# Attention with gated experts: the output projection in a bank of its own, and a new order of the vector engine's list

**Profile.** The page is one execution under the profiler, slowest core; times in us unless marked ns, Lnnn a source line. Parts: engine busy times, 40 slices in busy tenths (PEclk is TensorE's granted clock), DMA queues, the critical chain, the costliest instruction groups (busy, mean ns, idle before and its releaser), DMA issues.

```text
span 623.0 us, 17900 instructions
## 1 busy us (share of the span) xinstructions
PE 559.6 (90%) x5099; PEld 492.2 (79%) x5100; DVE 455.4 (73%) x1400; ACT 432.0 (69%) x1630; POOL 272.4 (44%) x573
## 2 busy tenths in 40 slices
PE   2898999999999999999999999999767999999991
PEld 2777888898988889898888989889655887778870
DVE  3688888887787878778787877877763666666676
ACT  2587778788787878778787877888743656555550
POOL 4146532425353342534334253432335664557762
PEclk9999999999999999999999999999987999999996
DMA  7050000000010100001000020000002332253486
GB/s 223 18 166 4 19 1 29 10 27 27 9 35 4 30 25 9 25 9 34 4 30 25 9 60 10 17 9 10 27 27 66 87 86 73 73 137 95 124 279 186
DMA packets 41197, 33.31 MB, mean 53 GB/s; under 512 B 5304, under 2 KB 37184, under 8 KB 41152
## 3 DMA queue, kind: packets, MB, share of 16 engines
q1 hardware_dynamic: 30864, 17.43, 10.8%
q0 software_dynamic: 4608, 9.51, 4.6%
q10 hardware_dynamic: 5680, 5.84, 3.0%
HBM read 19.03 MB, written 13.73 MB: 53 GB/s over the span
## 4 chain that ended last, share of the span: by engine, by line
PE 31%; DVE 23%; issue 22%; POOL 10%; ACT 7%; DMA 3%; POOLq 1%; SPq 1%; DVEq 1%; ACTq 0%
PE pj L1140 5%; DVE p_buf L1396 4%; PE pj L947 4%; ACT p_buf L720 3%; DVE neg_maxa L1385 3%; DVE xn L1193 2%; POOL rs L519 2%; DVE neg_maxb L1385 2%; PE sb L908 2%; PE sa L908 2%; POOL sorted_rows L607 2%; DVE rows L1203 2%; PE pj L908 2%; PE m L1115 2%; DVE qkT L1283 2%
## 5 line engine op out<-in xcount | busy, mean ns | idle before, releaser
L720 ACT ACTIVATE p_buf<-sa,neg_maxa 128x128 f32<-128x128 f32 x256 | 94.7, 397 | 59.8 <-DVE neg_maxa L1385 59.8
L666 POOL DMA_INDIRECT results<-p_buf,places x80 | 77.8, 973 | 49.5 <-issue 26.8
L720 ACT ACTIVATE p_buf<-sb,neg_maxb 128x128 f32<-128x128 f32 x256 | 95.7, 397 | 0.0
L730 ACT COPY pT_buf<-m 128x512 f32<-128x512 f32 x128 | 75.6, 590 | 21.1 <-PE m L1009 21.1
L1009 PE MATMUL m<-ident,p_buf 128*128 128x128 f32 x512 | 79.2, 278 | 7.5 <-DVE lg L1216 6.9
L607 POOL DMA_INDIRECT sorted_rows<-rows,slot x64 | 67.5, 1055 | 31.7 <-issue 18.2
L947 PEld LDWEIGHTS pj<-woT,oT 128*128 128x128 f32 x512 | 59.6, 191 | 25.4 <-ACT v L703 23.4
L947 PE MATMUL pj<-woT,oT 128*128 128x128 f32 x512 | 65.6, 281 | 12.2 <-ACT v L703 10.3
L1009 PEld LDWEIGHTS m<-ident,p_buf 128*128 128x128 f32 x512 | 59.8, 147 | 11.2 <-DVE lg L1216 9.4
L996 PE MATMUL sa<-qkT 64*128 64x128 f32 x512 | 67.0, 280 | 1.0 <-DVE qkT L1283 0.8
L996 PE MATMUL sb<-qkT 64*128 64x128 f32 x512 | 67.3, 280 | 0.0
(11 more groups left out here) (200 smaller groups left out, 1643.8 us busy)
## 6 DMA issues: line engine op xcount, KB each, us to landing
xt<-sorted_rows SPq DMA_DIRECT2D x64, 65.0 KB, 1.9
qkT<-results ACTq DMA_DIRECT2D x7, 512.0 KB, 4.4
x_in<-in_x SPq DMA_DIRECT2D x16, 128.0 KB, 2.2
c_in<-in_ctx SPq DMA_DIRECT2D x16, 128.0 KB, 2.3
out<-qkT ACTq DMA_DIRECT2D x8, 256.0 KB, 2.5
results<-p_buf,places POOLq DMA_INDIRECT x80
sorted_rows<-pad_rows SPq DMA_DIRECT2D x2, 520.0 KB, 5.4
sorted_rows<-pad_rows SPq DMA_DIRECT2D x16, 65.0 KB
```

Of the source, the lines that this page charges most:

```text
L666: nc.gpsimd.indirect_dma_start(results, bass.IndirectOffsetOnAxis(places[:, r:r + 1], axis=0), y[:, r, :], None)\
L720: op = nc.scalar.activation(p_buf[:, c, place, i * P:(i + 1) * P], s_ps[o][c][:, i * P:(i + 1) * P], ACT.Exp, bias=neg_max[c][:, o, i:i + ...
L730: nc.scalar.copy(pT_buf[:, o, c, :], m_ps[c][:, :]).then_inc(probsT_ready[c], 1)
```

**Old kernel.**

- time, median of 3: 623.73 us (623.5 to 625.26)
- the profiled execution, its time: 624.86 us
- the profiled execution, its span: 623.0 us
- TensorE busy: 559.6 us, 90%
- VectorE busy: 455.4 us, 73%
- ScalarE busy: 432.0 us, 69%
- GpSimd busy: 272.4 us, 44%
- TensorE busy from 60 to 440 us: 363.7 of 380 us
- TensorE busy from 440 to 480 us: 28.3 of 40 us, granted clock 0.74 in the second half

**Reference program.**

```python
scaling = 1.0 / math.sqrt(D_HIDDEN)
qh = (query @ Wq.T).reshape(b, q, N_HEAD, D_HIDDEN) * scaling     # query = layernorm(x)
kh = (key @ Wk.T).reshape(b, k, N_HEAD, D_HIDDEN)                 # key = value = ctx
vh = (value @ Wv.T).reshape(b, k, N_HEAD, D_HIDDEN)
attn = jax.nn.softmax(jnp.einsum('bqhd,bkhd->bhqk', qh, kh), axis=-1)
out = jnp.einsum('bhqk,bkhd->bqhd', attn, vh).reshape(b, q, N_HEAD * D_HIDDEN)
x = x + jnp.tanh(g_xattn[0]) * (out @ Wo.T + bo)
...
xt = layernorm(x).reshape(-1, D)
topk_vals, topk_idx = jax.lax.top_k(xt @ router_w.T, 2)
g = jax.nn.sigmoid(topk_vals); g = g / (g.sum(axis=-1, keepdims=True) + 1e-10)
for e in range(E):                                                # E = 8
    ge = jnp.sum(jnp.where(topk_idx == e, g, 0), axis=-1)
    h = jax.nn.silu(xt @ w_gate[e]) * (xt @ w_up[e])
    out = out + ge[:, None] * (h @ w_down[e])
x = x + jnp.tanh(g_ffn[0]) * out
```

**Patch.** The output projection (`WO`) is no longer a fill in the `pj` banks: it goes to `m_ps[0]`, one of the two banks in which probabilities are turned and values are summed, and it follows slot G (`output`). The turn of the normalized rows (`X2`) becomes a fill at the step's end, and the logits go to the same `pj` bank, one step later, between the first two turns of probabilities. The two `m` banks change places. ScalarE moves the attention's values one exponential sooner. VectorE's list has another order: maxima are found between moves, the normalization of rows and of x and the gates stand elsewhere. In the last body the parts of the plan, the gates and the ranks are put at other places, both batches of unit 13 are scattered in its third step, and some of the late batches' logits and gates move into the first tiles. The diff, cut:

```diff
 def fills_at(j, first, last):
-    if q == 1 and not (first and us == 0 or last and us == BU - 1):
+    if q == 1 and not (first and us == 0 or last):
         slots["E"].append(("RK", 0, us - 1))
-    if last and j == 1:
-        slots["E"].append(("CT", 0, 0))
...
-    slots["H"].append(("WO", 0, j))
-    if last and j == STEPS - 1:
+    if last and q == 1:
         slots["H"].append(("RK", 0, us - 1))
+    if last and j == 1:
+        slots["H"].append(("CT", 0, 0))
+    if not (first and j == 0):
+        slots["H"].append(("X2", 0, j - 1))
...
-        gu_ps, xt_ps, ht_ps, y_ps = s_ps[0], m_ps[0], [m_ps[1], s_ps[1][0]], pj
+        gu_ps, xt_ps, ht_ps, y_ps = s_ps[0], m_ps[1], [m_ps[0], s_ps[1][0]], pj
...
 # GpSimd, a step
-                    if not bd.first:
+                    if bd.last and j == 2:
+                        for b in range(UB):
+                            scatter_batch(us, b)
+                    elif not bd.first and not (bd.last and j == 3):
                         scatter_batch(us, q)
...
 # ScalarE, a step
                     run("E")
-                    exp_new(0, 3)
+                    exp_new(0, 2)
                     move_values(n, 0)
-                    exp_new(3, 5)
+                    exp_new(2, 4)
                     move_values(n, 1)
                     run("F")
-                    exp_new(5, 8)
+                    exp_new(4, 6)
                     if q == 1 and not (bd.first and us == 0):
                         gate_exps(bd.unit(us - 1), (us + 1) % BU)
-                    if not early:
-                        move_x2(n - 1, m_ps[0])
-                    exp_new(8, 10)
                     run("G")
-                    exp_new(10, HELD)
+                    exp_new(6, 16 if bd.last and j == 1 else HELD)
+                    if not (early or bd.last and j == STEPS - 1):
+                        move_x2(bd.find("X2", 0, j))
...
 # TensorE, a step
                     for o in range(OB):
                         for c in range(2):
-                            if o == 0 and not (bd.first and j < 2):
-                                pe.wait_ge(logits_moved if c else x2T_ready, n - 1)
+                            if (o, c) == (0, 1) and not early:
+                                if not (bd.first and j == 1):
+                                    logits(n - 2, bd.find("X2", 0, j - 1))
+                                pe.wait_ge(out_moved, n)
                             turn_probs(n, j, o, c)
                             run("ABCD"[2 * o + c])
...
                     run("F")
-                    ends = bd.last and j + AHEAD >= STEPS
-                    if not (early or ends):
-                        pe.wait_ge(oT_ready, OB * n + 1)
-                        turn_x2(n - 1, (j - 1) % BB, m_ps[0])
                     run("G")
-                    run("H")
-                    if ends:
-                        turn_x2(n - 1, (j - 1) % BB, m_ps[0])
-                    if not early:
-                        logits(n - 1, m_ps[1])
+                    output(n)
+                    for name, part, ref, f in bd.slot(j, "H"):
+                        if not (bd.last and j == STEPS - 1 and name == "X2"):
+                            fill(name, part, ref, f, bd)
...
+            def output(b):
+                pe.wait_ge(oT_ready, OB * (b + 1))
+                for o in range(OB):
+                    for i in range(4):
+                        mm = nc.tensor.matmul(m_ps[0][:, 0:P], oT[:, o, i * P:(i + 1) * P], woT[:, 4 * o + i, :],
+                                              start=o == 0 and i == 0, stop=o == OB - 1 and i == 3)
+                mm.then_inc(out_done, 1)
...
 # VectorE, a step
+                    ends = bd.last and j + AHEAD >= STEPS
                     if first:
                         stats_x(2, 0, 32)
                     else:
-                        add_attention(bd.batch(j - 1), bd.find("WO", 0, j - 1))
+                        add_attention(bd.batch(j - 1))
+                    if not first:
+                        stats_x2(bd.batch(j - 1))
+                    if ends:
+                        normalize_next(0)
+                    if bd.last and j == 2:
+                        gate_unit(bd.unit(us - 2), us)
+                        count_tiles(0)
                     if not (bd.first and j < 2):
-                        move_logits(n - 2, (j - 2) % BB, m_ps[1])
-                    run("A")
-                    if not first:
-                        stats_x2(bd.batch(j - 1), bd.find("WO", 0, j - 1))
-                    if q == 0 and not bd.first:
-                        gate_unit(bd.unit(us - 2), us)
+                        move_logits(n - 2, (j - 2) % BB, bd.find("X2", 0, j - 1))
                     if q == 1 and not (bd.first and us == 0):
-                        select(bd.unit(us - 1), (us + 1) % BU)
+                        select(bd.unit(us - 1), (us + 1) % BU, [bd.find("X2", 0, j - k) for k in (2, 1)])
+                    if q == 0 and not (first or bd.last):
+                        norm_x(bd.unit(us + 2), us)
                     run("B")
                     if q == 1 and not (bd.last or bd.ending and us == 1):
                         stats_x(bd.unit(us + 3), (us + 1) % BU, 16 * ((us + 3) // 2 + 1) + 16 * bd.it)
-                    run("C")
+                    if q == 0 and not bd.first and not (bd.last and j == 2):
+                        gate_unit(bd.unit(us - 2), us)
                     if first:
                         norm_x(2, 0)
+                    run("D")
+                    if not ends:
+                        for c in range(2):
+                            find_max(n + AHEAD, 0, c)
+                    run("E")
+                    if not ends:
+                        for c in range(2):
+                            find_max(n + AHEAD, 1, c)
+                    if bd.last and j == 3:
+                        find_first_rows(0)
                     if not first:
                         norm_x2(bd.batch(j - 1), (j - 1) % BB, None if bd.first or (bd.second and j == 0) else
                                 16 * K * (bd.it + (-1 if j == 0 else 0)))
-                    run("D")
-                    run("E")
-                    if not (bd.last and j + AHEAD >= STEPS):
-                        for o in range(OB):
-                            for c in range(2):
-                                find_max(n + AHEAD, o, c)
-                    if not (bd.last and j + 1 >= STEPS):
-                        normalize(n + 1, j + 1, 0)
-                    run("F")
-                    if q == 1 and not (bd.last or bd.ending and us == 1):
-                        norm_x(bd.unit(us + 3), (us + 1) % BU)
+                    if not ends:
+                        normalize_next(0)
                     run("G")
-                    if not (bd.last and j + 1 >= STEPS):
-                        normalize(n + 1, j + 1, 1)
-                    run("H")
-                    if bd.last and j == 1:
-                        f = bd.find("CT", 0, 1)
-                        dve.wait_ge(pj_moved[f.bank], f.moved)
-                        count_tiles(0)
+                    normalize_next(1)
                     if bd.last and j == 2:
                         find_experts(0)
-                        find_first_rows(0)
+                    run("H")
...
 # TensorE, the tiles
-            pe.wait_ge(x2T_ready, B - 1)
-            pe.wait_ge(logits_moved, B - 1)
-            wait_moved(pe, [Fill(TAIL - 2), Fill(TAIL - 1)])
...
-            tiles_body(0, first=True)
-            tiles_body(1, between={RING // 2: lambda: turn_x2(B - 1, BB - 1, fill_ps[2])})
-            tiles_body(2, between={0: lambda: logits(B - 1, fill_ps[2])})
+            tiles_body(0, first=True, between={1: lambda: fill("X2", 0, STEPS - 2, late_x2, LAST),
+                                               2: lambda: logits(B - 2, late_x2)})
+            tiles_body(1, between={RING // 2: lambda: fill("X2", 0, B - 1, LateFill(0), None)})
+            tiles_body(2, between={0: lambda: logits(B - 1, LateFill(0))})
```

More of the change, by code:

```diff
@@ L703, in move, with move_x2 @@
                     nc.scalar.copy(projected(name, part, us), fill_ps[f.bank][:, :]).then_inc(pj_moved[f.bank], 1)
[L705 to L708 removed]
+            def move_x2(f):
+                act.wait_ge(pj_full, f.full)
+                nc.scalar.copy(x2T[:, :], fill_ps[f.bank][:, 0:P]).then_inc(x2T_ready, 1)
             def exps(b, j, heads, early=False):
@@ L778, in exp_next @@
                     def exp_next(a, b):
-                        if not (bd.last and j + 1 >= STEPS):
+                        if not (bd.last and j + AHEAD >= STEPS):
                             exps(n + 1, j + 1, range(HELD + a, HELD + b), bd.first and j == 0)
@@ L855, in tiles_body @@
                     t = RING * it + r
-                    if r == RING // 2 and between:
-                        between()
+                    if between and r in between:
```

(68 more changed lines are left out.)

41 lines of the change are left out of this document (19 added, 22 removed).

**Forecast.** TensorE was taken to bound the steady steps and VectorE the last body. The sum was 623.7 less 7 less 7, or 609.7 us, with 8 chances in 10 between 602 and 617 us.

**After the run.** The kernel now needs 3.4% less time.

The changed kernel took 603.07 us (median of 4, 601.78 to 603.51) against 623.92 us (median of 4, 623.5 to 625.26) for the kernel before: ratio 0.9659, 95% interval 0.9638 to 0.968, so 20.85 us or 3.4% less. The span of the profiled execution fell from 623.0 to 600.0 us.

A forecast was written before the change was run, and what follows sets the result against it.

The forecast's parts named there:

- the steady term: Steady attention steps, TensorE the limit: of 14.5 us of matmul waits about 7 us were expected back.
- the bank: Output projection, steady steps: TensorE waited 9.7 us in 21 waits for ScalarE to empty a value projection's bank.
- the one of the small turn: Steady steps: TensorE waited 2.0 us at the small turn of the rows; the turn now waits after the projection.
- the same three places: Steady-step matmul waits: 9.7 us at the output projection, 2.8 us for VectorE moving logits, 2.0 us at the small turn.
- The rival: VectorE's new order reaches moves or probabilities later: 0.5 us more in 32 steps, about 633 us; slower by over 0.3%: 0.07.
- The last body: Last body, VectorE the limit: of 7.3 us of TensorE waits nearly all, about 7 us, expected back.
- Both named causes: Last body: tables put behind the normalization, and the first region's last scatter a step earlier; together about 7 us back.
- The term of the tile: End of the last body: TensorE waits 3.31 us for the first sorted tile; the earlier scatter should recover nearly all.

**Why the prediction was right in direction, low in size and wrong in one cause.**

The prediction was 609.7 us, the sum of 7 us in the steady steps and 7 us in the last body. Measured were 603.07 us and 20.85 us gained. The time lies inside the range of 602 to 617, near its lower end.

**The main cause of the measured outcome is VectorE's new order in the steady steps.** With VectorE's old list put back in all bodies but the last, and nothing else undone, the kernel took 616.13 us instead of 603.07. Its stretch from the output projection of batch 0 to that of batch 29 took 392.85 us instead of 380.61; the kernel before had 390.99, so nothing of the 10.4 us gained there is left. Against the kernel before on the same chip its ratio was 0.985 (0.9814 to 0.9886), the change's 0.9659. The old list waits for GpSimd's root (45.7 us in 27 waits between 60 and 440 us) in front of the maxima of the next scores; so ScalarE has its exponentials late (63.8 us of waiting, against 27.5), the values of the present batch late behind them, and TensorE waits for the values ahead of the output projection (16.7 us in 13 waits at the weight loads). The root alone doesn't explain it: with only the normalization that waits for it put back ahead of the maxima, the stretch took 380.61 us, as in the change. It is the whole list that makes the maxima late enough.

**The step that failed is the cause of the steady term.** The prediction laid it on the bank: the projection waited for ScalarE to empty the bank of a value projection, and the change takes it out of there. With that wait, and the one of the small turn, put back alone, the kernel took 602.93 us, no more than without them. The profile had named the last to arrive, and it arrived late because VectorE's list had made it late. The wait for the bank is worth something only beside a late ScalarE: with VectorE's old list the two waits made the stretch 4.4 us longer, with the new list 0. Seen from the other side, the old list cost 12.2 us without the waits and 16.6 us with them. That the term of 7 us came near the 10.4 us measured is therefore in part luck.

**What stays open.** The kernel with both the old list and the two waits took 397.21 us in the stretch, 6.2 us more than the kernel before. What was left of the change there (the logits a step later in TensorE's list, the small turn at the step's end, the values one exponential sooner) costs that much beside the old list, and which part does is not shown; VectorE stood 10.3 us for the logits in the kernel with the old list alone, which the kernel before doesn't show. So how the 10.4 us divide in the kernel before is not shown: neither the new order alone nor the bank alone was put into it.

**The size of the steady term was too small**, 7 us against 10.4. It was summed from the idle time of matmuls, 14.5 us, and halved. The idle time of the weight loads at the same three places was 34.1 us, and 17.3 us at the places that had taken over after the change. But neither prices the loss: with the two waits put back in the changed kernel, the loads' idle time rose from 17.3 to 22.4 us, the matmuls' fell from 9.5 to 3.5, and the stretch took 380.60 us instead of 380.61.

**The rival was the gain, with its sign turned.** The prediction saw VectorE's order as the strongest way to a slower kernel, 0.5 us a step, since normalizations stand ahead of moves. It looked at what moved forward in the list and not at what the maxima had waited behind: in the kernel before VectorE stood 44.4 us for the root ahead of them. VectorE was not busier than after the change (455.4 us and 453.0 us); it stood at another place.

**The last body was right in mechanism**, 7.3 us of waits and about 7 us forecast; the stretch from batch 29's projection to the first tile gave 8.3 us. Both named causes are shown, each by undoing it alone: with the tables at their old places the kernel took 607.55 us, 4.5 us more, with the last scatter split again 610.43 us, 7.4 us more. These are more than 8.3 us together, and both end in a late first tile (456.72 and 459.17 us, against 452.27); no kernel had both undone. The term of the tile was mis-sized if taken alone, 3.31 us against 7.4: once the rest is faster, the late tile is waited for longer. One thing the prediction read wrong: it put all tables behind the normalization of the rows, but the table of first rows stands ahead of it in the last step. That place matters. With the normalization ahead again, the kernel took 608.5 us, and the loss lay in the last body, 24.36 us from batch 29's projection to the first tile against 19.17: VectorE stood 3.58 us for the root ahead of the table, which ended 21.6 us behind batch 29's projection instead of 16.2.

**Two small terms were not in the sum**: 2.6 us up to the first projection and 1.7 us in the tiles. The clock gives little of the second. In the kernel before TensorE sat idle for the 3.31 us ahead of 473.59, and the first tiles ran at the lower clock (granted clock 0.50 from 474 to 478 us, the level of 1.2 GHz, and 0.93 in the next 4 us), while after the change it was 1.00 from 450 to 474 us. The kernel before in 4 us windows (busy us of PE, PEld, DVE, ACT and POOL, then the granted clock):

```profile
470.00:474.00 4.00, 0.69 (x3) 0.37 (x3) 1.43 (x9) 1.35 (x2) 1.75 (x7) 0.72 0.17 43
474.00:478.00 4.00, 3.23 (x10) 2.35 (x10) 1.20 (x4) 1.07 (x4) 2.77 (x3) 0.50 0.54 127
478.00:482.00 4.00, 4.00 (x26) 3.50 (x25) 2.14 (x9) 2.61 (x9) 1.92 (x4) 0.93 0.14 40
```

But from the first turn of a tile to the ninth it took 12.40 us before and 12.19 after, only 0.2 us less. With the scatter split again, TensorE idled for 6.34 us, the granted clock was 0.50 and 0.58 in the 8 us from 458 us, and the same turns took 13.41 us, 1.2 us more than in the change. The Trainium skill, TensorE: Matmul & The Clock Gate, section on what is actually happening, states that the throttled clock is the default and activity releases it; the trace agrees, as these rows show. The rest of the 1.7 us is open: with VectorE's old list and the two waits, which leave the tiles as the change has them, the stretch from the first tile to the end took 149.08 us at a granted clock of 1.00 around the first tile, close to the 149.41 us of the kernel before. The 2.6 us come with other moves in the start and were not tried apart; in the eight traces of kernels with the new start, some with an edit there too, the first projection stood at 51.61 to 53.69 us, so the term is known only as 1.4 to 3.5 us.

**What to carry to other kernels.**

Follow a wait one engine further: the bank was late because ScalarE was, ScalarE because VectorE stood for GpSimd in front of something urgent. In an engine that runs a fixed list, put whatever waits for a long chain elsewhere (here the root on GpSimd) behind the work on which the next engine hangs. For a matmul queue, read the idle time of the weight loads beside that of the matmuls, and take neither for the price: here one rose and the other fell while the steps took the same time. Expect that a lateness below the slack costs nothing and beyond it shows in the step, so undoing one part alone can show zero for a part that costs 4.4 us beside another. Compare kernels by a stretch with both ends inside the stage, since the start alone differed by 2 us between kernels whose steps took the same time. Where a stage begins with data that an earlier one scatters, pull the last scatter ahead of anything that only serves the stage after it.

**What the runs showed of the hardware.**

Two sizes were larger than the operations suggest. With VectorE's old list put back, GpSimd's six operations on 128x1 elements for the inverse root ran from 305.07 to 307.56 us in one step, 2.5 us, of which VectorE stood for 2.22, although each is only 0.19 to 0.57 us long: their starts lie 0.37 to 0.75 us apart. And from the start of the last indirect write to the first turn of a tile read back from memory 5.2 to 5.4 us pass, in the kernel before and in the one with the scatter split.
